# Two PSUM banks for the norms and projections of the coming window, one for the feed-forward chain

**Profiler page.** The page is one execution under the profiler, slowest core; times in us unless marked ns, Lnnn a source line. Parts: engine busy times, 40 slices in busy tenths (PEclk is TensorE's granted clock), DMA queues, the critical chain, the costliest instruction groups (busy, mean ns, idle before and its releaser), DMA issues. The chain is left out here.

```text
span 2116.1 us, 34379 instructions
## 1 busy us (share of the span) xinstructions
PE 1739.5 (82%) x13530; PEld 1105.6 (52%) x13530; DVE 1245.1 (59%) x1625; ACT 1005.8 (48%) x1751; POOL 867.8 (41%) x596
## 2 busy tenths in 40 slices
PE   5987997989889587788788786778888898758987
PEld 3764675867668255555455453244444444313555
DVE  2665445444443489888988983365546545234875
ACT  4664454545545556555556561234444444422433
POOL 3773564655557176776677692022110000000000
PEclk9988999999999688887888896588889888865987
DMA  3220000000000100000000001000000000000000
GB/s 100 61 61 24 6 1 5 0 0 5 0 5 0 60 1 1 1 1 1 1 1 1 1 1 32 1 2 2 1 1 2 1 1 2 1 0 1 7 7 12
DMA packets 8423, 21.53 MB, mean 10 GB/s; under 512 B 1056, under 2 KB 2464, under 8 KB 7840
## 3 DMA queue, kind: packets, MB, share of 16 engines
q1 hardware_dynamic: 8288, 19.63, 2.9%
HBM read 18.58 MB, written 1.05 MB: 9 GB/s over the span
## 5 line engine op out<-in xcount | busy, mean ns | idle before, releaser
L1469 POOL TENSOR_TENSOR mb_hc<-mb_st,mb_cr 128x1024 f32<-128x1024 f32 x128 | 317.4, 2493 | 154.0 <-DVE mb_st L1560 147.3
L1560 DVE TENSOR_TENSOR_SCAN mb_st<-mb_da,psum 128x1024 f32<-128x1024 f32 x128 | 289.2, 2275 | 37.9 <-PE psum L1222 28.2
L1222 PE MATMUL psum<-mb_dg,mb_dut 64*128 64x256 f32 x1024 | 172.5, 462 | 65.8 <-DVE mb_st L1560 60.9
L1109 POOL TENSOR_TENSOR ffn_hl<-ffn_h,ffn_hh 128x512 fp32r<-128x512 f32 x128 | 164.8, 1289 | 140.3 <-ACT ffn_hh L1013 140.0
L1054 DVE SCALAR_TENSOR_TENSOR ffn_h<-psum,pack_ffn,ffn_s 128x512 f32<-128x512 f32 x128 | 95.8, 751 | 155.9 <-ACT ffn_s L1023 151.0
L1389 ACT ACTIVATE mb_da<-mb_dt,decay 128x512 f32<-128x512 f32 x256 | 169.8, 714 | 24.2 <-POOL mb_dt L1482 24.0
L1246 PEld LDWEIGHTS psum<-pack_const,mb_hc 128*128 128x128 f32 x1024 | 139.1, 161 | 42.0 <-issue 30.2
L1246 PE MATMUL psum<-pack_const,mb_hc 128*128 128x128 f32 x1024 | 157.9, 305 | 2.3 <-POOL mb_hc L1469 2.3
L1222 PEld LDWEIGHTS psum<-mb_dg,mb_dut 64*128 64x128 f32 x1024 | 105.4, 217 | 101.1 <-issue 73.7
L1956 POOL TENSOR_TENSOR ca_keptt<-ca_probt,pack_const 128x512 f32<-128x512 f32 x32 | 41.6, 1301 | 264.5 <-ACT ca_probt L1841 264.5
L1023 ACT ACTIVATE ffn_s<-psum,pack_ffn 128x512 f32<-128x512 f32 x128 | 87.9, 689 | 111.8 <-PE psum L384 111.6
(11 more groups left out here) (379 smaller groups left out, 4053.1 us busy)
## 6 DMA issues: line engine op xcount, KB each, us to landing
pack_mamba<-pack_experts_dram SPq DMA_DIRECT2D x32, 256.0 KB, 2.7
pack_cross<-pack_cross_dram SPq DMA_DIRECT2D x1, 3086.0 KB, 10.1
pack_setup<-pack_setup_dram SPq DMA_DIRECT2D x1, 1313.0 KB, 6.7
pack_last<-pack_last_dram SPq DMA_DIRECT2D x1, 1088.5 KB, 5.7
tokens<-xT_dram SPq DMA_DIRECT2D x4, 256.0 KB, 8.1
out_dram<-tokens SPq DMA_DIRECT2D x4, 256.0 KB, 2.1
pack_mamba<-pack_mamba_dram SPq DMA_DIRECT2D x1, 894.0 KB, 5.0
slots<-gatew_dram SPq DMA_DIRECT2D x5, 128.0 KB, 2.1
```

The lines of the kernel that those rows point to most:

```text
L1109: nc.gpsimd.tensor_tensor(Hl[:, i % 4, :], H[:, i % 2, :], Hh[:, i % 4, :].bitcast(F32), ALU.subtract).then_inc(low, 1)
L1222: ins = matmul(k.ps[2 * (u % 2) + b][:, t * 256:(t + 1) * 256], duT[rows, ph % 2, p, t * P:(t + 1) * P], dg[rows, u // GN % DGR, p, :], st ...
L1469: nc.gpsimd.tensor_tensor(hC[:, u % STR, :].rearrange("p (t n b l) -> p b t n l", t=2, n=GN, b=2), st[:, u % STR, :].rearrange("p (b t n l ...
L1560: nc.vector.tensor_tensor_scan(st[:, u % STR, :][:, way], a[:, way], x[:, way], 0.0, ALU.mult, ALU.add).then_inc(ran, 1)
```

**Old kernel.**

| | before |
|---|---|
| median of 3 runs | 2112.76 us (2097.3 to 2113.78) |
| profiled execution, its own time | 2117.86 us |
| its span | 2116.1 us |
| busy over the span: TensorE / VectorE / ScalarE / GpSimd | 82% / 59% / 48% / 41% |
| granted TensorE clock, mean over the span | 0.852 |

**Task.**

```python
def _mha(x, y, wq, wk, wv, li1_w, ..., causal):
    xn = _ln(x, lnx_g, lnx_b)
    yn = _ln(y, lny_g, lny_b)
    q = jnp.einsum('bsc,hcd->bhsd', xn, wq)
    k = jnp.einsum('btc,hcd->bhtd', yn, wk)
    v = jnp.einsum('btc,hcd->bhtd', yn, wv)
    a = jax.nn.softmax(jnp.einsum('bhsd,bhtd->bhst', q, k) * D ** (-0.5), axis=-1)
    if causal:
        ...
        a = a * mask
    o = jnp.einsum('bhst,bhtd->bhsd', a, v)
    ...
    x_out = x + o @ li1_w + li1_b
    h = jax.nn.gelu(_ln(x_out, ln3_g, ln3_b) @ li2_w + li2_b, approximate=False)
    return x_out + h @ li3_w + li3_b
```

**Modification.** The norms and projections alternate between banks 6 and 7. The feed-forward chain keeps bank 5, apart from `u1` and `u3`, which use bank 6 between `j6` and `j10`; for that, `j8` is put on bank 7, as `j7` and `j9` are. The one semaphore that counted the copies out of bank 7 becomes two, one for ScalarE's copies and one for VectorE's, and each matmul waits for the last reader of its own bank.

```diff
+        by_dve = lambda n: n in ("j1", "j3", "j5", "j7", "j9", "j11")
+        useB, gotB, ownB, beforeB, held = {}, {}, {}, {}, {}
         for x in range(NW):
-            for n in (["cx", "mx"] if x < NCH else ["cx", "cc", "mx", "mc"]) + [f"j{i}" for i in range(12)]:
+            heads = ["cx", "mx"] if x < NCH else ["cx", "cc", "mx", "mc"]
+            for i, n in enumerate(heads + [f"j{i}" for i in range(12)]):
                 useB[n, x] = len(useB)
-        bankA = lambda n, v: k.ps[5 + useA[n, v] % 2]
-        bankB = k.ps[7]
+                gotB[n, x] = 1 + sum(by_dve(m) == by_dve(n) for m, _ in gotB)
+                ownB[n, x] = 7 if i % 2 or n == "j8" else 6
+                beforeB[n, x] = held.get(ownB[n, x])
+                held[ownB[n, x]] = n, x
+        bankA = lambda n, v: k.ps[6 if n in ("u1", "u3") else 5]
+        bankB = lambda n, x: k.ps[ownB[n, x]]
+
+        def wait_got(eng, n, x):
+            eng.wait_ge(dve_gotB if by_dve(n) else act_gotB, gotB[n, x])
...
             def score(u):
-                pe.wait_ge(gotB, useB["j7", v] + 1)
+                wait_got(pe, "j6", v)
+                wait_got(pe, "j7", v)
...
             def weigh(u):
-                pe.wait_ge(gotB, useB["j11", v] + 1)
+                wait_got(pe, "j10", v)
+                wait_got(pe, "j11", v)
...
             def take_a(n, v):
-                i = useA[n, v]
-                if i >= 2:
-                    pe.wait_ge(gotA, i - 1)
+                if n in ("u2", "u3", "li3"):
+                    pe.wait_ge(gotA, useA[{"u2": "u0", "u3": "u1", "li3": "u2"}[n], v] + 1)
+                elif n == "u1":
+                    if v + 2 < NW:
+                        wait_got(pe, "j6", v + 2)
+                elif useA[n, v]:
+                    pe.wait_ge(gotA, useA[n, v])
                 return bankA(n, v)
...
             def take_b(n, x):
-                if useB[n, x]:
-                    pe.wait_ge(gotB, useB[n, x])
+                if beforeB[n, x]:
+                    wait_got(pe, *beforeB[n, x])
+                if n == "j10" and x >= 2:
+                    pe.wait_ge(gotA, useA["u3", x - 2] + 1)
+                return bankB(n, x)
```

More of the change, by code:

```diff
@@ L1652, in cross @@
             "put_a", "got_a", "rooted_a", "resd", "rchain", "normed", "outd"))
-        putB, gotB, rootedB, xnd, ynd = (k.sem(f"ca_{s}") for s in ("put_b", "got_b", "rooted_b", "xnd", "ynd"))
+        putB, act_gotB, dve_gotB, rootedB, xnd, ynd = (k.sem(f"ca_{s}") for s in (
+            "put_b", "act_got_b", "dve_got_b", "rooted_b", "xnd", "ynd"))
         begun, begun_sq, begun_root, entered = (k.sem(f"ca_{s}") for s in ("begun", "begun_sq", "begun_root", "entered"))
         useA = {(n, v): 10 * v + i for v in range(NW) for i, n in enumerate(("li1", "c1", "m1", "u0", "u1", "u2", "u3", "li3", "c2", "m2"))}
-        useB = {}
+        by_dve = lambda n: n in ("j1", "j3", "j5", "j7", "j9", "j11")
+        useB, gotB, ownB, beforeB, held = {}, {}, {}, {}, {}
         for x in range(NW):
-            for n in (["cx", "mx"] if x < NCH else ["cx", "cc", "mx", "mc"]) + [f"j{i}" for i in range(12)]:
+            heads = ["cx", "mx"] if x < NCH else ["cx", "cc", "mx", "mc"]
+            for i, n in enumerate(heads + [f"j{i}" for i in range(12)]):
                 useB[n, x] = len(useB)
-        bankA = lambda n, v: k.ps[5 + useA[n, v] % 2]
-        bankB = k.ps[7]
+                gotB[n, x] = 1 + sum(by_dve(m) == by_dve(n) for m, _ in gotB)
[6 more added lines that the diff above has]
+            eng.wait_ge(dve_gotB if by_dve(n) else act_gotB, gotB[n, x])
         units = k.ps_all[:, 0:2, 0:256].rearrange("p n (g k) -> p n g k", k=SEQ)
@@ L1758, in center_x @@
                     pe.wait_ge(entered, x + 1)
-                take_b("cx", x)
+                bank = take_b("cx", x)
                 src = x3[:, cols(WINDOWS[x][0])] if x >= NCH else x1[:, cols(WINDOWS[x][0])]
-                matmul(bankB, w["center"], src, start=True, stop=True).then_inc(putB, 1)
+                matmul(bank, w["center"], src, start=True, stop=True).then_inc(putB, 1)
             def mean_x(x):
-                take_b("mx", x)
-                pe.wait_ge(gotB, useB["cx", x] + 1)
-                matmul(bankB, w["mean"], sqB[:, 0, :], start=True, stop=True).then_inc(putB, 1)
+                bank = take_b("mx", x)
+                wait_got(pe, "cx", x)
+                matmul(bank, w["mean"], sqB[:, 0, :], start=True, stop=True).then_inc(putB, 1)
             def center_context(x):
                 pe.wait_ge(k.loaded["context"], 16)
-                take_b("cc", x)
-                matmul(bankB[0:64, :], w["center64"], k.context[:, cols(WINDOWS[x][0])], start=True, stop=True).then_inc(putB, 1)
+                bank = take_b("cc", x)
+                matmul(bank[0:64, :], w["center64"], k.context[:, cols(WINDOWS[x][0])], start=True, stop=True).then_inc(putB, 1)
             def mean_context(x):
-                take_b("mc", x)
-                pe.wait_ge(gotB, useB["cc", x] + 1)
-                matmul(bankB[0:64, :], w["mean64"], sqB[0:64, 1, :], start=True, stop=True).then_inc(putB, 1)
+                bank = take_b("mc", x)
+                wait_got(pe, "cc", x)
+                matmul(bank[0:64, :], w["mean64"], sqB[0:64, 1, :], start=True, stop=True).then_inc(putB, 1)
             def project(x, j):
@@ L1781, in project @@
                 pe.wait_ge(xnd if j < 4 else ynd, x + 1)
-                take_b(f"j{j}", x)
+                bank = take_b(f"j{j}", x)
                 if j < 4:
-                    ins = matmul(bankB, w[m + "wq"][:, j * P:(j + 1) * P], xn[:, :], start=True, stop=True)
+                    ins = matmul(bank, w[m + "wq"][:, j * P:(j + 1) * P], xn[:, :], start=True, stop=True)
                 elif j < 8:
-                    ins = matmul(bankB, w[m + "wk"][:, (j - 4) * P:(j - 3) * P], y, start=True, stop=True)
+                    ins = matmul(bank, w[m + "wk"][:, (j - 4) * P:(j - 3) * P], y, start=True, stop=True)
                 else:
-                    ins = matmul(bankB, y[:, (j - 8) * PAIR:(j - 7) * PAIR], w[m + "wv"], start=True, stop=True)
+                    ins = matmul(bank, y[:, (j - 8) * PAIR:(j - 7) * PAIR], w[m + "wv"], start=True, stop=True)
                 ins.then_inc(putB, 1)
@@ L1889, in square_b @@
                     act.wait_ge(ynd, x)
-                copy(cenB[0:rows, i, :], bankB[0:rows, :])
-                nc.scalar.activation(sqB[0:rows, i, :], bankB[0:rows, :], ACT.Square).then_inc(gotB, 1)
+                copy(cenB[0:rows, i, :], bankB(n, x)[0:rows, :])
+                nc.scalar.activation(sqB[0:rows, i, :], bankB(n, x)[0:rows, :], ACT.Square).then_inc(act_gotB, 1)
             def root_b(n, x, rows, i):
                 act.wait_ge(putB, useB[n, x] + 1)
-                nc.scalar.activation(rstdB[0:rows, i, :], bankB[0:rows, :], ACT.Ln, bias=w["eps"][0:rows]).then_inc(gotB, 1)
-                act.wait_ge(gotB, useB[n, x] + 1)
+                nc.scalar.activation(rstdB[0:rows, i, :], bankB(n, x)[0:rows, :], ACT.Ln, bias=w["eps"][0:rows]).then_inc(act_gotB, 1)
+                act.wait_ge(act_gotB, gotB[n, x])
                 nc.scalar.activation(rstdB[0:rows, i, :], rstdB[0:rows, i, :], ACT.Exp, scale=-0.5).then_inc(rootedB, 1)
@@ L1902, in copy_projected @@
                     act.wait_ge(mixed if j >= 8 else scored, NU * (x - 1))
-                copy((Q, K, V)[j // 4][:, x % 2, j % 4, :], bankB).then_inc(gotB, 1)
+                copy((Q, K, V)[j // 4][:, x % 2, j % 4, :], bankB(f"j{j}", x)).then_inc(act_gotB, 1)
             for c in range(NCH):
@@ L2047, in copy_projected @@
                     dve.wait_ge(mixed if j >= 8 else scored, NU * (x - 1))
-                nc.vector.tensor_copy((Q, K, V)[j // 4][:, x % 2, j % 4, :], bankB).then_inc(gotB, 1)
+                nc.vector.tensor_copy((Q, K, V)[j // 4][:, x % 2, j % 4, :], bankB(f"j{j}", x)).then_inc(dve_gotB, 1)
             for c in range(NCH):
```

**After the run.** Run time went down by 4.5%.

| | before | after |
|---|---|---|
| median | 2113.27 us (4 runs) | 2018.88 us (4 runs, 2011.85 to 2022.19) |
| ratio to before | | 0.955, 95% interval 0.9502 to 0.9597 |
| profiled execution, its own time | 2117.86 us | 2019.11 us |
| its span | 2116.1 us | 2017.3 us |

What follows compares the result with a forecast made beforehand. The prediction took TensorE to bound the cross stage; 56.6 us of projection waits removed, less 9 us at u1 and 8 us for VectorE, leaves about 40 us, from 2112.8 to 2072 us, with a range of 2046 to 2096 us.

Steps and rivals of the forecast that it cites:

- the wait that the prediction named: Cross stage: each norm or projection matmul waits until its predecessor's result is copied out of bank 7; projections 56.6 us.
- TensorE sets the pace in this stage: Cross stage: TensorE is busy 434.96 of 530 us, VectorE 264.95 and ScalarE 216.76, so the remaining chain is TensorE's.
- the projections lose their 56.6 us of waiting: Cross-stage projections: with two banks each waits for the copy before the last one, removing 20.9 + 29.2 + 6.5 us.
- about 9 us come back: Feed-forward matmul u1 waits for the copy of j6, six times at an estimated 1.5 us, less than 2.50 us each.
- about 8 us turn into waits for VectorE: Before the next transpose: some gain becomes waiting for VectorE's copy and softmax product, estimated at 8 us.
- a denser TensorE may raise the granted clock: Cross stage: the clock, only 0.74 in one stretch, may rise with a denser TensorE; nothing was counted for it.
- nearly all of the waiting is for ScalarE's copies: Cross-stage projections: nearly all of the 56.6 us is waiting for ScalarE's copies of the transposed tile and projection.
- The way to a slower end: Stalls move to the transposes and u1 adds 2.50 us six times: 2112.8 + 15, about 2128 us; slower by over 1%: 0.04.

**Why the prediction was wrong.**

The direction was right, and so was the wait that the prediction named; the size was wrong because the prediction counted only one half of what that wait cost. The change freed each norm and projection matmul of the coming window from waiting until the result before it had been copied out of the same PSUM bank. That saved 102.5 us in the cross stage, the one that computes the second layer's two attention blocks. The main cause is a pair: 46.8 us of TensorE's gaps went, and 55.7 us of the matmuls' own time, because TensorE no longer stood still in those gaps and was granted the higher clock. The forecast had only the first. The gaps alone would have given about 2066 us (2113.27 - 46.8, an estimate), inside the stated range.

- That TensorE sets the pace in this stage: right. With its gaps shortened, the stage followed, from 547.0 to 444.5 us, while VectorE and ScalarE did the same work in nearly the same busy time.
- That the projections lose their 56.6 us of waiting: nearly right; 5.5 us remained. The two norm matmuls used the same bank, and their waits fell by 8.4 us, from 16.2 to 7.8 us; the sum had left them out.
- That about 9 us come back where the feed-forward matmul `u1` now waits for the copy of projection `j6`: too much; the trace after shows 0.8 us of such waiting. The estimate went by a wait of 2.50 us, which was the longest of ten such waits, 19.1 us together, and in it ScalarE ran, between its copies of the transposed tile and of the projection, two steps of a norm as well (0.68 and 0.63 us).
- That about 8 us turn into waits for VectorE before the transposes: a little low; the transposes waited 7.8 us before and 18.7 us after, 10.9 us more.
- In sum the gaps fell by 51.1 us at the projections and 8.4 us at the norms and grew by 10.9 us at the transposes and 1.8 us elsewhere, which leaves 46.8 us where the forecast had about 40 us. That the two lie so near is partly luck, as the errors of the terms cancel in part.
- That a denser TensorE may raise the granted clock, for which the prediction counted nothing and gave no reason: this is the step that failed. The term was worth 55.7 us, more than all that was counted. The kernel with every old wait put back, and one useless matmul ahead of 40 of those waits, shows that the clock hangs on these gaps: its real matmuls took 391.2 us against 446.5 us with the same waits and empty gaps, and it ran in 2082.9 us against 2114.25 us.
- That nearly all of the waiting is for ScalarE's copies: true of the gaps (50.8 of the 56.6 us), too strong for the time. With only ScalarE's waits put back the kernel took 2088.2 us, against 2114.25 us with all of them; the other waits, mostly for VectorE's copies, opened 9.6 us of gaps and cost 27.3 us of the stage, as the matmuls took 17.7 us longer with them, at a clock of 0.83 against 0.86.
- The way to a slower end (stalls merely moving to the transposes, and `u1` adding 15 us) did not come about: 10.9 us moved, and `u1` cost 0.8 us.

That the low clock cost time could be seen in the profile before, though not how much of it this change would give back. The K projection's matmuls took 916 ns in the mean, while matmuls of the feed-forward's second layer with as many columns took 594 ns; the stage had a granted clock of 0.83, and around 1560 us the clock fell from 1.00 to 0.50 over two slices of 10 us in which TensorE was busy for only 7.75 and 7.50 us. In the timeline before, a projection that came 2.25 us late (line 1784) was followed within 4 us by scores at 0.81 us (line 1684) and a product at 1.51 us (line 1711), which had taken 0.69 and 0.90 us a slot earlier:

```profile
1487.10 0.69 PE L1684 MATMUL psum<-ca_k,ca_q 32*64 32x64 f32 x32
1487.72 0.90 PE L1711 MATMUL psum<-ca_keptt,ca_v 64*32 64x64 f32 x32
...
1493.22 1.10 PE L1784 MATMUL psum<-ca_xn,pack_cross 128*128 128x512 f32 x2 [2.25 <-ACT ca_q L1841]
1494.24 0.81 PE L1684 MATMUL psum<-ca_k,ca_q 32*64 32x64 f32 x32
1494.98 1.51 PE L1711 MATMUL psum<-ca_keptt,ca_v 64*32 64x64 f32 x32
```

The Trainium skill, on its page "TensorE: Matmul & The Clock Gate", Part 1, says that "the default state is throttled, and activity releases the throttle". The traces here agree: with all the old waits in place, filling the gaps with useless work, and nothing else, took the clock of the stage from 0.83 to 0.93.

Two banks could be used without a new wait worth naming: the kernel with the two banks and all the old waits ran in 0.9984 of the time of before (0.9959 to 1.0009), so where the writes go is by itself neither a cost nor a gain that the runs could tell.

**What to carry to other kernels.**

In this stage a wait of TensorE, which sets the pace, had two prices: the gap, and the longer matmuls of the stretch behind it. Before sizing such a change, read the granted clock of the stage and compare the mean of a matmul there with that of the same shape where the clock is 1.00; if the gaps to be removed lie in the slow stretches, the difference belongs in the sum, at least as the upper end of the range. A second PSUM bank, so that a matmul waits for the copy before the last one, is worth taking from a chain that hardly needs it, as the feed-forward chain here: its first-layer matmuls waited 3.5 us before and 4.1 us after.

**What the runs showed of the hardware that was not expected.**

Adding 40 matmuls (42.7 us of TensorE) whose results are thrown away to the kernel with two banks and all the old waits made it 31 us faster, 2082.9 us against 2114.25 us, because the other matmuls of the stage took 55.3 us less, at a granted clock of 0.93 instead of 0.83. Doubling them took the clock on to 0.96 and the others to 379.9 us, but cost more than it gave, 2091.52 us.
